# Three fp8 weight conversions moved from ScalarE to VectorE in the first attention layer, and a fourth moved forward on ScalarE

### Which function is being tuned?

```python
x = x + _L0_attn_ref(_layernorm(x), L0_attn_w_qkv, ...)     # causal, 16 heads of 32
x = x + _L0_xattn_ref(_layernorm(x), ctx_2048, ctx_2048)    # "feature" in the kernel
x = x + _L0_ffn_ref(_layernorm(x), L0_ffn_w_gating, L0_ffn_w_linear)   # "mlp"
...
def _L0_ffn_ref(x, w_gating, w_linear):
    def _qdot(x, w, out_dtype=BF16):
        return jnp.dot(x.astype(E4M3), w.astype(E4M3), preferred_element_type=out_dtype)
    ff_gate = _qdot(x, w_gating[0])
    gate_value = jax.nn.gelu(ff_gate)
    ff1 = _qdot(x, w_gating[1])
    return _qdot(gate_value * ff1, w_linear)
...
```

### Which lines change?

Three conversions (`L040`, `L051`, `L041`) leave ScalarE's list in the first attention and enter VectorE's, between `M2` and `S30`. The conversion `L061` leaves the head of ScalarE's list in the next stage ("feature") and takes the place of `L041`. VectorE's form of the conversion is a copy with a cast to fp8; no conversion in the kernel before used it. The number of conversions is the same.

```diff
         "ACT": """
 T0 T1 L000 L010 P00 L011 P01 P10 L020 L001 P11 c0 P02 P12 R0 L030 E00 c1 E01 L021 L031 P03 E02 P13 R1 E03 L050 E10
-E11 E12 L040 L051 V0 V1 E13 L060 L041 R2 D0 E20 E21 E22 E23 D1 C0 R3 E30 D2 C1 E31 E32 E33 L080 C2 D3 C3 L090 L081
+E11 E12 V0 V1 E13 L060 L061 R2 D0 E20 E21 E22 E23 D1 C0 R3 E30 D2 C1 E31 E32 E33 L080 C2 D3 C3 L090 L081
 """.split(),
         "DVE": """
-Y0 Y1 T0 T1 L000 P00 L010 P01 P10 P11 S00 S01 S02 S03 M0 P02 P12 S10 S11 S12 S13 M1 P03 P13 S20 S21 S22 S23 M2 S30
+Y0 Y1 T0 T1 L000 P00 L010 P01 P10 P11 S00 S01 S02 S03 M0 P02 P12 S10 S11 S12 S13 M1 P03 P13 S20 S21 S22 S23 M2 L040 L051 L041 S30
 S31 S32 S33 M3 Q0 C0 Q1 C1 Q2 C2 Q3 C3 A0 N0 A1 N1
 """.split(),
...
     "feature": {
...
         "ACT": """
-L061 L100 y0 y1 e0 e1 e2 L070 e3 L101 L091 L071
+L100 y0 y1 e0 e1 e2 L070 e3 L101 L091 L071
 """.split(),
```

### What did one profiled run look like?

One profiled execution on the slowest core, in us unless ns is written; L12 is line 12 of the kernel. 1 busy time (PEld: TensorE's weight loads), 2 busy tenths in 40 slices (PEclk: granted clock), 3 DMA queues, 4 the chain that ended last, 5 costly groups with the idle time before them and its releaser, 6 DMA issues.

```text
span 346.6 us, 7684 instructions; the slowest of 8 cores (340.4 to 346.6 us)
## 1 busy us (share of the span) xinstructions
PE 298.5 (86%) x3192; PEld 201.9 (58%) x3192; DVE 217.1 (63%) x402; ACT 184.5 (53%) x282; POOL 78.5 (23%) x125
## 2 busy tenths in 40 slices
PE   2688878799985895977889999979999999999996
PEld 2466444545872584544465544569666767867782
DVE  3437547765389535256878677584776778763463
ACT  2447777747697633445524676631556645645420
POOL 5154920101200672393010000000000000037500
PEclk9999999999998999898999999999999999999999
DMA  7978859513970006808100000007265474700001
GB/s 190 293 249 233 315 162 306 217 48 119 282 269 0 0 9 243 298 2 296 72 2 0 4 2 2 2 2 275 91 213 191 145 268 167 293 2 0 3 0 61
DMA packets 10130, 46.14 MB, mean 133 GB/s; under 512 B 1376, under 2 KB 1392, under 8 KB 10096
## 3 DMA queue, kind: packets, MB, share of 16 engines
q1 hardware_dynamic: 10096, 45.65, 39.4%
HBM read 45.12 MB, written 0.52 MB: 132 GB/s over the span
## 4 chain that ended last, share of the span: by engine, by line
PE 58%; DVE 20%; ACT 10%; issue 5%; DMA 4%; POOL 2%; SPq 0%; ACTq 0%; DVEq 0%
PE bank L1582 19%; PE bank L1596 10%; PE bank L768 7%; PE bank L1346 3%; PE bank L1390 3%; DVE sb_work L1001 3%; PE bank L776 3%; DMA sb_stage<-attn_w 3%; PE bank L794 2%; PE bank L1370 2%; ACT sb_freg L440 2%; POOL sb_wreg L463 2%; PE bank L860 1%; DVE sb_bn L569 1%; DVE sb_wreg L449 1%
## 5 line engine op out<-in xcount | busy, mean ns | idle before, releaser
L463 POOL TENSOR_TENSOR sb_wreg<-sb_stage,sb_wreg 128x256 bf16<-128x256 f32 (+1 forms) x64 | 44.8, 734 | 127.2 <-ACT sb_wreg L438 126.5
L1582 PE MATMUL bank<-sb_yhi_reg,sb_freg 128*128 128x256 bf16 x256 | 43.6, 273 | 0.7 <-DVE sb_ylo_reg L1667 0.7
L438 ACT CAST sb_wreg<-sb_stage 128x1024 bf16<-128x1024 f32 (+1 forms) x28 | 33.9, 1230 | 8.1 <-PE bank L1596 6.3
L1582 PE MATMUL bank<-sb_ylo_reg,sb_freg 128*128 128x256 bf16 x128 | 34.9, 273 | 0.0
L607 PE MATMUL bank<-sb_ident 128*128 128x128 bf16 x440 | 29.3, 222 | 5.0 <-DVE sb_bn L569 4.7
L1582 PE MATMUL bank<-sb_yhi_reg,sb_wreg 128*128 128x256 bf16 x184 | 31.8, 273 | 1.4 <-DVE sb_work L1726 0.9
L768 PE MATMUL bank<-sb_yhi_reg,sb_wreg 128*128 128x256 bf16 x128 | 27.2, 307 | 6.6 <-DVE sb_wreg L449 1.7
L607 PEld LDWEIGHTS bank<-sb_ident 128*128 128x128 bf16 x440 | 26.1, 99 | 9.9 <-DVE sb_bn L569 5.9
L585 POOL TENSOR_TENSOR sb_rstd<-sb_var,sb_neghalf 128x1 f32<-128x1 f32 x12 | 7.6, 637 | 106.4 <-DVE sb_var L573 106.4
L1582 PEld LDWEIGHTS bank<-sb_yhi_reg,sb_freg 128*128 128x128 bf16 x256 | 25.0, 98 | 4.6 <-DVE sb_ylo_reg L1667 0.9
L449 DVE TENSOR_TENSOR sb_freg<-sb_stage,sb_freg 128x1536 bf16<-128x1536 f32 x12 | 20.9, 1754 | 6.9 <-ACT sb_freg L438 6.9
(11 more groups left out here) (185 smaller groups left out, 626.4 us busy)
## 6 DMA issues: line engine op xcount, KB each, us to landing
sb_stage<-moe_w SPq DMA_DIRECT2D x28, 768.0 KB, 5.7
sb_stage<-mlp_w SPq DMA_DIRECT2D x16, 768.0 KB, 9.5
sb_stage<-attn_w SPq DMA_DIRECT2D x16, 512.0 KB, 10.8
sb_x<-x SPq DMA_DIRECT2D x2, 256.0 KB, 2.9
sb_bias_o<-attn_bo SPq DMA_DIRECT2D x1, 512.0 KB, 13.5
sb_context<-ctx SPq DMA_DIRECT2D x1, 512.0 KB, 15.3
sb_ct<-ctx_t SPq DMA_DIRECT2D x1, 512.0 KB, 17.0
out<-sb_x SPq DMA_DIRECT2D x2, 256.0 KB, 2.1
```

The source lines that it names most:

```text
L438: nc.scalar.copy(there[0], whole).then_inc(s.hi[n], 1)
L463: ins = nc.gpsimd.tensor_tensor(there[1][:, at], whole[:, at], there[0][:, at], ALU.subtract)
L1582: ins = nc.tensor.matmul(bank[t % 2][:, 0:S], w[which][:, c, :], y[:, c, :], start=(c == 0 and k == 0), stop=(c == KC - 1 and k == 2))
```

### How long did it take before?

| | |
|---|---|
| time, median of 3 runs | 349.6 us (348.55 to 350.66) |
| the profiled execution | 348.33 us; span of its slowest core 346.6 us |
| spans of the 8 cores | 340.4 to 346.6 us |
| busy: PE, DVE, ACT, POOL | 298.5, 217.1, 184.5, 78.5 us |
| chain that ended last: PE, DVE, ACT, issue, DMA | 58%, 20%, 10%, 5%, 4% |
| fp8 conversions on ACT (L440), 16 of them | 22.8 us, 1479 ns each |

### Did it help?

About level: a run takes 0.38% more time than it did.

The kernel became slightly slower: 351.43 us (median of 20 runs) against 350.15 us for the kernel before (20 runs, the three of the first table among them), a ratio of 1.0038 with a 95% interval of 1.0019 to 1.0056. The profiled execution took 352.01 us; the span of its slowest core, core 0, is 350.3 us, and the eight spans run from 340.8 to 350.3 us. Cores start their work up to 3 us apart in both traces, so stretches are compared here, and not only clock times.

The account below looks back on a forecast made before the run. TensorE and VectorE, not ScalarE, were taken to bound the kernel where the change acts. The kernel before, 349.6 us, plus 0.4 us for delayed maxima, minus 0.1 us from the next stage, gave 349.9 us, range 348.4 to 351.9 us.

Parts of the forecast that it names:

- The likeliest case: Whole kernel: time within 0.5% of the kernel before, chance 0.56, against 0.15 for faster and 0.29 for slower.
- the sum: Whole kernel: 349.6 us before, plus 0.4 us for delayed maxima on VectorE, minus 0.1 us from the next stage, gives 349.9 us.
- what ScalarE gives up lies off the path: First attention: two conversions fewer ahead of ScalarE's value copies bring nothing, as the second copy already waited 0.94 us for TensorE.
- The forecast 0.1 us: Next stage: ScalarE's row of four conversions shortens by about 1.4 us, but its cast follows VectorE's tile; at most 0.1 us gained.
- the three conversions just fit into VectorE's idle 4.90 us: VectorE before the fourth group's maxima: three copies, at most 5.3 us, delay the first maximum by 0 to 0.4 us.
- the 0.4 us that the sum took: VectorE's first maximum of the fourth group: upper end of its forecast delay, passed on in full to the kernel's time.
- The way to a slower end: VectorE's gap: copies wait for GpSimd's subtractions, maxima start some 2.5 us late, time 352 us; slower by over 0.5%: 0.29.

### Why was the prediction right in its range and incomplete in its reason?

The main cause of the measured outcome, 351.43 against 350.15 us: the three fp8 copies on VectorE and a subtraction on GpSimd (the last conversion of the first attention's weights) take turns, the subtraction took 4.71 us instead of 2.56 us, and the stage slot that it frees took its next load 2.15 us later. The loads behind it came later too (all but the second half of load 10, whose slot the fourth moved conversion frees early), and on four of eight cores ScalarE stood for 1.18 to 3.36 us at a feed-forward conversion that has time enough itself but lies ahead of a step of the attention's path. Delaying GpSimd by 2.2 us in the kernel before, with no copy on VectorE, gave 351.78 us (350.10 us without the delay, in the same set of runs) and the same waits; the three copies alone, without the fourth conversion moved, gave 351.68 us; with the change in place and that subtraction moved ahead of GpSimd's bias addition, the kernel took 350.28 us and the waits were gone.

Point by point:

- The time and its range. 349.9 us was forecast, within 348.4 to 351.9; measured were 351.43 us. The forecast difference was 0.3 us, the measured one 1.3 us. The likeliest case, within 0.5%, came. That the time fell into the range is in part luck: the path that made it longer was not in the sum, and the range reached 2.3 us above the kernel before, where the sum reached 0.3 us. Of the 1.5 us between 349.9 and 351.43 us, 0.55 us is the kernel before, 349.6 us in three executions and 350.15 us in twenty.
- That what ScalarE gives up lies off the path: held for the two conversions ahead of the value copies. After the change ScalarE waited 1.38 and 2.00 us for TensorE ahead of its two value copies, so the freed time became idle time. Moving the fourth conversion forward alone gave 350.22 us against 350.10, no gain. The forecast 0.1 us from a quicker start of the next stage's cast didn't come: on two cores of the changed kernel the conversion ahead of that cast waited for its transfer, and the cast began 0.80 and 0.32 us late.
- That the three conversions just fit into VectorE's idle 4.90 us, with a delay of 0 to 0.4 us for the maxima behind them: they fitted, the delay was 0, and the 0.4 us that the sum took is the term to be replaced. The three copies took 4.78 us with their waits for GpSimd, and VectorE was ready 0.24 us before TensorE. The estimate behind it was off: about 1.7 us for each copy, from a two-input subtraction of the same width (1.75 us), where a copy takes about 0.82 us of its own. The rest of the 4.78 us is waiting.
- The way to a slower end was named at the right pair of engines, but with the wrong victim. It had VectorE wait for GpSimd and the maxima start 2.5 us late (its own terms, 3 x 1.7 + 3 x 0.64 + 1.2 - 4.9, come to 3.3 us, or to 2.7 us if the first copy waits for the longer instruction alone). The copies did wait, but fitted all the same; the engine whose loss counted was GpSimd, which lost 2.15 us.
- The step that failed is the sum, 349.6 + 0.4 - 0.1: it took the delay of the maxima as the only price. It left out what GpSimd's subtraction releases. The rows read ahead of the prediction had its span, 42.00 to 44.56 us, and the program says that this step frees the slot of load 7; that 2 us there would be felt 13 us later, at a conversion on another engine, was not followed. In the kernel before, that conversion began 12.8 us after the slot was freed (44.56 to 57.31 us) and did not wait. After the change ScalarE was ready for it 10.8 us after the slot was freed (47.20 to 57.96 us), and it began after 12.45 us.
- The measured loss of 1.3 us is less than the largest wait, 3.36 us. Only some cores waited, cores end up to 10 us apart, and the time is that of the slowest; how a wait on one core becomes the time of the whole was not followed further.

### What carries over to other kernels?

Before work goes into a gap on VectorE, look at what GpSimd does in that gap and what it releases: a copy from SBUF to SBUF that fits on VectorE can still make GpSimd late, and a late slot delays every load asked for behind it. A step with no hurry of its own, set ahead of a hurried one in an engine's list, passes such a delay on to the path. An idle gap is free only if the neighbours that share something with the engine are idle too, or have nothing waiting behind them.

Before the difference of two profiled spans is put down to a change, compare a late stretch that the change doesn't touch. Here such a stretch took 166.75 us in one profile and 169.4 us in the other, with a granted clock of 0.81 for part of it.

### What did the runs show of the hardware beyond that?

A copy of 128x1536 from f32 to fp8 on VectorE takes about 0.82 us, an estimate (from the end of the GpSimd piece at 43.88 us to the copy's end at 44.70 us), against 1.48 us on ScalarE, so it is quick for its size but takes turns with GpSimd.

In some traces TensorE stood still in the middle of a group of 24 equal matmuls that wait for nothing in the program. With the subtraction moved ahead of the bias addition, core 4 shows it in TensorE's timeline:

```profile
51.06 0.50 PE L827 MATMUL bank<-sb_split 32*128 32x256 bf16 x10 [0.18 <-ACT sb_work L924]
52.62 0.45 PE L827 MATMUL bank<-sb_split 32*128 32x256 bf16 x14 [1.06 <-issue]
```

The hole was 1.45 and 1.60 us on cores 0 and 6 of the same run, 0.78 us on core 0 of the kernel before, and 1.33 us on one core of the kernel with only the fourth conversion moved forward; it accounts for most of the 19.4 to 20.2 us stretches on cores where no transfer was waited for. It always stands between the 10th and the 11th matmul. Shortly before it the trace shows one packet of 16 KB on a queue for instructions, here in the kernel before, core 0, 51 to 52.6 us:

```profile
q8 instruction: 1, 0.02, 3.7%
```

This packet started at 51.16 us and the 11th matmul at 53.39 us. On the five cores with a hole the 11th matmul came 2.19 to 2.32 us after the packet's start. On the 43 other cores of the six profiles it came 2.36 to 6.43 us after it; where it was 2.58 us there was a hole of 0.23 us, elsewhere none. So TensorE very likely waited there for its own instructions, which came late; that the packet is TensorE's is inferred from this. The packet started 5.5 to 6.2 us after the fourth group's first maximum on the cores with a hole, and 0.2 to 2.1 us after it in the three kernels that free the slot late, whose weight transfers start again only about then: none of their 24 cores had the hole. That weight transfers hold the packet up fits with this, but was not tried.
